# An adaptive-norm transformer layer with attention and eight experts: the first norm of two batches at another place in the schedule, experts without a lag, the first expert's slots split in halves

**Profile.** The page is one execution under the profiler, slowest core; times in us unless marked ns, Lnnn a source line. Parts: engine busy times, 40 slices in busy tenths (PEclk is TensorE's granted clock), DMA queues, the critical chain, the costliest instruction groups (busy, mean ns, idle before and its releaser), DMA issues.

```text
span 368.9 us, 6854 instructions
## 1 busy us (share of the span) xinstructions
PE 267.9 (73%) x2550; PEld 167.3 (45%) x2550; DVE 231.0 (63%) x591; ACT 154.8 (42%) x233; POOL 155.2 (42%) x204
## 2 busy tenths in 40 slices
PE   2679287685988387888988888772069999999500
PEld 2323133332345134345444433352059999999400
DVE  4747867849676635976968593177454666663316
ACT  4456045554745446446755365511025333332100
POOL 6819200336402919371404450767400555556710
PEclk9969759988899859899989998955558999999855
DMA  6069692040666232549000104200231334311166
GB/s 185 10 170 210 183 149 25 2 131 16 186 128 86 76 122 66 145 107 155 5 3 22 39 3 135 84 17 29 87 86 62 120 124 128 119 59 59 48 169 181
DMA packets 37633, 34.41 MB, mean 93 GB/s; under 512 B 4315, under 2 KB 33860, under 8 KB 37600
## 3 DMA queue, kind: packets, MB, share of 16 engines
q1 hardware_dynamic: 30712, 23.33, 26.5%
q0 software_dynamic: 3712, 9.07, 7.6%
q10 hardware_dynamic: 3176, 1.58, 1.6%
HBM read 17.27 MB, written 16.92 MB: 93 GB/s over the span
## 4 chain that ended last, share of the span: by engine, by line
PE 46%; DVE 15%; POOL 11%; issue 10%; ACT 8%; DMA 5%; SPq 3%; POOLq 1%; ACTq 0%; DVEq 0%
PE ps L929 10%; PE ps L914 7%; PE ps L841 7%; PE ps L712 7%; ACT probs L1027 3%; DVE mx L1174 3%; PE ps L720 3%; PE ps L851 3%; SPq L410 2%; DMA stack_q<-neg_t 2%; ACT probs L1062 2%; POOL slot_dram L672 1%; PE ps L763 1%; PE ps L900 1%; POOL rstd L600 1%
## 5 line engine op out<-in xcount | busy, mean ns | idle before, releaser
L1027 ACT ACTIVATE probs<-ps 128x1024 f32<-128x1024 f32 x80 | 81.2, 1023 | 73.7 <-PE ps L720 70.2
L1174 DVE TENSOR_REDUCE mx<-ps 128x2 f32<-128x768 f32 (+1 forms) x96 | 79.2, 864 | 22.4 <-PE ps L720 21.6
L681 POOL DMA_INDIRECT back_dram<-probs,dst x40 | 39.3, 983 | 49.9 <-DVE probs L1315 37.2
L841 PE MATMUL ps<-probs,v_sb 128*32 128x256 f32 (+3 forms) x512 | 52.7, 488 | 0.7 <-ACT probs L1027 0.7
L720 PE MATMUL ps<-halves 64*128 64x128 bf16 (+2 forms) x640 | 51.9, 242 | 0.0
L672 POOL DMA_INDIRECT slot_dram<-h,slot x32 | 32.4, 1011 | 41.0 <-DVE h L1275 31.9
L712 PE MATMUL ps<-stack_q,stack_k 50*128 50x512 bf16 (+3 forms) x256 | 34.0, 327 | 16.0 <-DMA stack_q<-neg_t 8.6
L1062 ACT ACTIVATE probs<-ps,b_t 128x640 f32<-128x640 f32 x32 | 25.3, 795 | 41.5 <-PE ps L914 40.7
L720 PEld LDWEIGHTS ps<-halves 64*128 64x128 bf16 x640 | 31.0, 102 | 15.0 <-issue 3.6
L929 PE MATMUL ps<-rope_s,probs 128*128 128x128 f32 x320 | 37.1, 276 | 0.2 <-ACT probs L1062 0.2
L929 PEld LDWEIGHTS ps<-rope_s,probs 128*128 128x128 f32 x320 | 36.6, 192 | 0.4 <-ACT probs L1062 0.4
(11 more groups left out here) (174 smaller groups left out, 448.1 us busy)
## 6 DMA issues: line engine op xcount, KB each, us to landing
piece_q<-piece SPq DMA_DIRECT2D x24, 128.0 KB, 2.4
piece_k<-piece SPq DMA_DIRECT2D x24, 128.0 KB
slot_dram<-empty POOLq DMA_DIRECT2D x8, 330.0 KB, 4.0
probs<-slot_dram SPq DMA_DIRECT2D x8, 330.0 KB, 3.9
stack_q<-piece_q SPq DMA_DIRECT2D x6, 384.0 KB, 6.2
stack_k<-piece_k SPq DMA_DIRECT2D x6, 384.0 KB, 10.2
back_dram<-empty POOLq DMA_DIRECT2D x8, 256.0 KB, 4.6
rope_c<-in_L_ffn_W SPq DMA_DIRECT2D x8, 256.0 KB, 3.7
```

Source lines behind the costliest of these rows:

```text
L681: pool.indirect_dma_start(back_dram[:, :], bass.IndirectOffsetOnAxis(ap=dst[:, e, n:n + 1], axis=0), y_sb[e % 2][:, n, :], None, bounds_ch ...
L841: last = nc.tensor.matmul(ps_o[VW * j:VW * (j + 1), kc * P:S], v_sb[b % 2][:, kc, h, :], probs[:, g % 2, u, a, col:col + w], start=(kc == ...
L1027: nc.scalar.activation(probs[:, g % 2, u, :, :], pair(it), ACT.Exp, scale=SCALE).then_inc(exp_done, 1)
L1174: last = nc.vector.tensor_reduce(mx[g % 2][:, :, j, tiles - 1], to[:, :, col:col + tiles * P], AX.X, ALU.max)
```

**Old kernel.**

- time, median of 3 runs (range): 369.96 us (367.35 to 371.38)
- the profiled execution's own time: 370.66 us
- its span: 368.9 us
- granted TensorE clock, mean over the span: 0.847
- busy share PE / DVE / ACT / POOL: 73% / 63% / 42% / 42%
- chain that ended last: PE 46%, DVE 15%, POOL 11%, issue 10%, ACT 8%, DMA 5%

**Reference program.**

```python
x = L0_attn_x                                   # (4, 512, 128)
mod = (_silu(L0_c) @ L0_wmod).reshape(4, 6, 1, -1)
sa, ca, ga, sb, cb, gb = (mod[:, i] for i in range(6))
...
h = _layernorm(x) * (1 + ca) + sa               # the first norm
x = x + ga * attn(h, W_Q, W_K, W_V, W_O)        # 16 heads of 8, rotary, causal softmax
h = _layernorm(x) * (1 + cb) + sb
x = x + gb * moe(h, Wr, W1, b1, W2, b2)         # 8 experts, top 2
return x

def moe(x, Wr, W1, b1, W2, b2):                 # T = 2048 tokens, capacity T * 1.25 / 8 = 320
    probs = softmax(xt @ Wr); topv, topi = top_k(probs, 2); topv = topv / sum(topv)
    onehot = one_hot(topi, E); keep = (cumsum(onehot, axis=0) <= capacity) * onehot
    w = einsum('tk,tke->te', topv, keep)
    h = gelu(einsum('td,edf->etf', xt, W1) + b1[:, None, :], approximate=False)
    y = einsum('etf,efd->etd', h, W2) + b2[:, None, :]
    return einsum('te,etd->td', w, y)
```

**Modification.** In the schedule, the statistics of the first norm of batches 2 and 3 stand 13 slots earlier, and the ScalarE activations 3 slots earlier. Among the experts, TensorE issues the output of e right behind the hidden layer of e and the transposes of e+1; VectorE's order is changed to match. In an output, the last product of tile 0 stands behind the first three of tile 1. The slots of expert 0 are cut in two halves, each with its own signal. The numbers of matmuls and of scatters stay as they are; expert 0 has three more VectorE instructions.

```diff
--- before.py
+++ after.py
@@ -118,7 +118,7 @@
     for b in range(1, B):
         g = NG * (b - 1)
         t = turn(b)
-        first = ((1, ("ln1", b)), (5, ("norm1", b)), (9, ("htr", b)), (13, ("proj", b, 0)), (17, ("proj", b, 1)))
+        first = ((-12, ("ln1", b)), (2, ("norm1", b)), (9, ("htr", b)), (13, ("proj", b, 0)), (17, ("proj", b, 1)))
         for n, it in (first if b > 1 else ()) + ((76, ("v", b)),):
             put(g, n, it)
 
@@ -388,6 +388,7 @@
                                                                           sem("base_done"))
         dve_step, pool_step = sem("dve_step"), sem("pool_step")
 
+        half_xt = sem("half_xt")
         xt_full, xt_done, w1_done = sem("xt_full"), sem("xt_done"), sem("w1_done")
         hid_full, hid_done = sem("hid_full"), sem("hid_done")
         y_full, y_done, dst_done = sem("y_full"), sem("y_done"), sem("dst_done")
@@ -902,7 +903,8 @@
 
             def hidden(e):
                 pe.wait_ge(w1_done, e + 1)
-                pe.wait_ge(xt_done, e + 1)
+                if e:
+                    pe.wait_ge(xt_done, e + 1)
 
                 products = ((w1_hi, xs_hi), (w1_hi, xs_lo), (w1_lo, xs_hi))
                 for f in range(FC):
@@ -910,6 +912,8 @@
                     if n >= 2:
                         pe.wait_ge(hid_done, n - 1)
                     for a in range(2):
+                        if n == 0:
+                            pe.wait_ge((half_xt, xt_done)[a], 1)
                         for i, (w, x) in enumerate(products):
                             last = nc.tensor.matmul(ps_hid[n % 2][:, a, :], w[e % 2][:, f * P:(f + 1) * P],
                                                     x[e % 2][:, a * HALF:(a + 1) * HALF], start=(i == 0),
@@ -922,24 +926,36 @@
                     if e and part < 2 * (e + 1):
                         pe.wait_ge(bias_done, part - 1)
                     for n in tiles:
-                        to = out_ps(e, n, n + 1)[:, 0, :]
-                        for f in range(FC):
-                            if n == 0:
+
+                        if n == 1:
+                            outputs(e, 1, range(FC - 1))
+                            pe.wait_ge(hid_done, FC * (e + 1))
+                            last = outputs(e, 0, (FC - 1,))
+                            if e == E - 1:
+                                last.then_inc(y_full, 1)
+                            last = outputs(e, 1, (FC - 1,))
+                        elif n == 0:
+                            for f in range(FC - 1):
                                 pe.wait_ge(hid_done, FC * e + f + 1)
-                            last = nc.tensor.matmul(to, hid[e % 2][:, f, n * P:(n + 1) * P], w2_sb[e % 2][:, f, :],
-                                                    start=(f == 0), stop=(f == FC - 1))
-                    last.then_inc(y_full, 1)
+                                last = outputs(e, 0, (f,))
+                        else:
+                            last = outputs(e, n, range(FC))
+                    if e < E - 1 or tiles[0]:
+                        last.then_inc(y_full, 1)
+
+            def outputs(e, n, fs):
+                for f in fs:
+                    last = nc.tensor.matmul(out_ps(e, n, n + 1)[:, 0, :], hid[e % 2][:, f, n * P:(n + 1) * P],
+                                            w2_sb[e % 2][:, f, :], start=(f == 0 and (n != 1 or e == E - 1)), stop=(f == FC - 1),
+                                            skip_group_check=True)
+                return last
 
             slots(0)
             for e in range(E):
+                hidden(e)
                 if e + 1 < E:
                     slots(e + 1)
-                if e < E - 1:
-                    hidden(e)
-                if e:
-                    output(e - 1)
-            hidden(E - 1)
-            output(E - 1)
+                output(e)
 
 
         @block.scalar
@@ -1281,9 +1297,12 @@
                     dve.wait_ge(pv_done, GROUPS)
                 if e >= 2:
                     dve.wait_ge(hid_full, FC * (e - 1))
-                link(nc.vector.tensor_scalar(xs_cut.bitcast(U32), ps_xt.bitcast(U32), HIGH, None, ALU.bitwise_and))
-                nc.vector.tensor_copy(xs_hi[e % 2][:, :], xs_cut)
-                nc.vector.tensor_tensor(xs_lo[e % 2][:, :], ps_xt, xs_cut, ALU.subtract).then_inc(xt_done, 1)
+                for part in (slice(0, HALF), slice(HALF, SLOTS)) if e == 0 else (slice(0, SLOTS),):
+                    link(nc.vector.tensor_scalar(xs_cut[:, part].bitcast(U32), ps_xt[:, part].bitcast(U32), HIGH, None,
+                                                 ALU.bitwise_and))
+                    nc.vector.tensor_copy(xs_hi[e % 2][:, part], xs_cut[:, part])
+                    nc.vector.tensor_tensor(xs_lo[e % 2][:, part], ps_xt[:, part], xs_cut[:, part], ALU.subtract
+                                            ).then_inc(xt_done if part.stop == SLOTS else half_xt, 1)
                 dve.wait_ge(xt_done, e + 1)
                 dve.wait_ge(xs_ld[e % 2], 16 * (e // 2 + 1))
                 link(nc.vector.tensor_tensor(w_both[:, :, :], xs[e % 2][:, :, D + 1:D + 1 + TOPK], choice[:, :, :], ALU.mult))
@@ -1319,13 +1338,11 @@
                 split_w1(e)
             gather(0)
             for e in range(E):
+                if 1 <= e and e + 1 < E:
+                    split_w1(e + 1)
                 if e + 1 < E:
                     gather(e + 1)
-                if 1 <= e and e + 1 < E:
-                    split_w1(e + 1)
-                if e:
-                    biased(e - 1)
-            biased(E - 1)
+                biased(e)
 
 
             dve.wait_ge(zeroed, FILLS)
```

**Forecast.** Bounds where the change acts: ScalarE, and TensorE behind it, waiting for GpSimd's offset in the norm, and the experts' start and end. 369.96 - 6 (norm) - 2.7 (experts) = 361.3 us, range 357.0 to 366.3 us.

**Outcome.** The edit saved 3.6% of the run time.

The kernel after took 356.32 us (median of 10 runs, 351.82 to 358.37), against 369.86 us for the kernel before beside it. The ratio is 0.9635 with a 95% interval of 0.9587 to 0.9684, some 13.5 us. In a second measurement it was 357.19 us against 366.93 us, a ratio of 0.9739 (0.9692 to 0.9785), 9.6 us. The kernel after differs by 0.9 us between the two, the kernel before by 2.9 us. The medians are of all executions, slow ones too, while the ratios, their intervals and the gains given with them are of the fast ones alone, so a ratio is not always the quotient of the two medians. The profiled execution took 355.31 us, with a span of 353.6 us, a mean granted clock of 0.862 and PE / DVE / ACT / POOL busy for 75% / 65% / 44% / 44% of it.

The account below looks back on a forecast made before the run.

Parts of the forecast that it names:

- 6 us from the first norm of batches 2 and 3: First norm of batches 2 and 3: statistics 13 slots earlier remove the offset wait; 6 us counted for both places.
- 2.7 us from the experts: Experts: about 1 us saved at the start and 1.75 us at the end, nothing in the middle; together 2.7 us.
- 4 us of the gain given back at later waits: Behind the norms of batches 2 and 3: later waits take part of the gain back, leaving 6 us for both.
- 8 us of ScalarE's waiting: Before the norms of batches 2 and 3: ScalarE's wait for GpSimd's offset, 2.89 and about 5 us, goes.
- up to 2 us of clock: At batches 2 and 3: up to 1 us more at each place, as TensorE's pause is short of a clock drop.
- half a cut and no transposes ahead of the hidden layer: Start of the experts: half a cut instead of a whole one and no transposes first save about 1 us.
- 1.75 us from scatters that no longer queue: End of the experts: last five scatters start with expert 7's tile 0; the last ends at 349.5 us, 1.75 us earlier.
- The middle of the experts: Between the experts' start and end: TensorE nearly always busy, 4.63 us per output, GELU and cut still hidden; no change.

**Why the prediction was too small in its main term.**

**The direction and the place were right.** The forecast was 361.3 us, 8.7 us below 369.96 us: 6 us from the first norm of batches 2 and 3 and 2.7 us from the experts. Measured were 356.32 us (13.5 us faster), just below the stated range of 357.0 to 366.3 us, and in a second measurement 357.19 us (9.6 us faster). That the second lies inside the range and near 8.7 us is partly luck, as two errors cancel: too little for the norm and too much for the experts. The main cause is the place of the norm's statistics. GpSimd's offset then is ready before ScalarE asks for it, and ScalarE's waits of 2.89 and 5.27 us are gone. With the norm moved and the experts as before the kernel took 358.77 us and, measured again, 360.43 us, ratios of 0.9792 (0.9705 to 0.9878) and 0.9825 (0.9795 to 0.9856); with the statistics alone moved it took 359.91 us (0.9804). With the experts alone changed it took 366.62 us, ratio 0.9994 (0.9962 to 1.0026).

**The step that failed: 6 us for the norm, with 4 us of the gain given back at later waits.** The forecast counted 8 us of ScalarE's waiting (2.89 us at batch 2, an estimated 5 us at batch 3) and up to 2 us of clock, and booked 6 us for it all. The waits were sized about right: the one for batch 3 was 5.27 us, and the way from the copy of values to the transposes became 4.7 us shorter there and 2.1 us at batch 2. In the traces almost nothing was given back behind them. From the copy of batch 2's values, through the place of batch 3, to the copy of batch 3's it is 57.15 us before and 49.50 us after, 7.65 us less, where the place itself had lost 7.75 us. From the copy of batch 1's values to that of batch 3's, the kernels with the old place of the norm take 109.52 and 108.64 us, those with the new one 97.33 to 98.73 us in four traces: 10 to 12 us, not 6. With the statistics alone moved it is 102.38 us, so the waits are 6 to 7 us of it. The engines take their items in one fixed order, and ScalarE and TensorE were both held by the one wait. VectorE, which had stood idle for 5.4 and 6.7 us, was behind them too, so no other engine was late once the wait had gone.

**How much of it reaches the whole time is less certain.** With the norm alone moved the whole time fell by 7.7 and by 6.4 us (the second with an interval of 5.3 to 7.5 us), not by the 10 to 12 us that the traces show between the two copies, and by itself that is near the forecast's 6 us. With the experts changed in both kernels, the norm is worth 9.4 us between separate measurements (366.62 and 357.19 us). The traces show where a part of the difference lies. The trace of the kernel before is of an execution of 370.66 us, slower than its medians of 366.93 to 369.86 us. And the kernels with the norm alone moved are slower outside the two copies: from the first exponential to the copy of batch 1's values they take 19.84 and 21.20 us, against 18.65 us before, and from the copy of batch 3's values to the last two exponentials 57.8 and 57.9 us, against 57.2 us. The rest is not located.

**The clock behind a pause was sized too low.** Up to 1 us was allowed at each place. At batch 3 TensorE's pause of 6.59 us was followed by a stretch at 0.50 (1.2 GHz), and 32 matmuls took 6.60 us; in the kernel after they took 3.63 us at 1.00. At batch 2 the same work fell from 5.10 to 3.63 us. Together that is 4.4 us where at most 2 us were allowed. That the pause is the cause is shown on the spot: with 24 and 36 needless matmuls in the two pauses, and ScalarE's waits left, both stretches took 3.63 us. In whole time that kernel took 367.44 us against 368.03 us (ratio 0.9972, 0.992 to 1.0024), so what the clock there is worth to the whole kernel is not shown. It is no fixed price either. In the kernel with the experts alone changed the pause was again 6.59 us and the stretch 5.17 us, and with the statistics alone moved the stretch still took 5.21 us behind a pause of 0.69 us, where the kernel after took 3.63 us behind 0.68 us. The Trainium skill ("TensorE: Matmul & The Clock Gate", section "What's actually happening") has the clock follow from how busy TensorE has lately been, judged on a beat that does not start with the kernel, so that the moment of a change varies. The lengths of 6.60 and 5.17 us behind the same pause of 6.59 us, and of 5.21 and 3.63 us behind pauses of 0.69 and 0.68 us, agree with that.

**The experts' 2.7 us were not there in the time.** Two parts were forecast. At the start, half a cut and no transposes ahead of the hidden layer were to give 1 us. TensorE did start the hidden layer of expert 0 earlier, 1.40 us behind the first cut instead of 3.2 us, but in the three traces of the new order it stayed at 0.50 for the first 10 us, where four of five traces of the old order reached full clock within them. The output of expert 7 then starts 71.98 us behind the first cut. In the old order it is 72.39 us with the late clock (the kernel before) and 70.69 us with the early one (the norm alone moved). So at equal clock the start gave 0.4 us and not 1 us. At the end, 1.75 us from scatters that no longer queue was right: from the start of that output to the last scatter it is 8.35 us in the new order and 9.99 us in the old one, 1.64 us less. From first cut to last scatter the new order takes 80.33 us, the old one 82.38 us with the late clock and 80.64 to 80.68 us in the four traces with the early one. At equal clock the 2.7 us are thus 2.05 us, and against the early clock 0.35 us or less. In whole time nothing was seen, with the experts alone changed (ratio 0.9994). That the new order itself brings the late clock is not shown.

**The middle of the experts was right.** No wait came in between a hidden layer, the next transposes and the output: an output takes 4.63 us in both kernels, and the turns follow at 8.86 us.

**What stays open.** The two measurements of the whole change differ (0.9635 and 0.9739), mostly in the kernel before, 369.86 and 366.93 us. And the whole change is 3.2 us faster than the moved norm alone (357.19 and 360.43 us), where the experts, the part that differs, explain 0.3 us in the traces. The rest is in attention and the routing, where the instructions are the same: one stretch of 631 matmuls takes 55.61 us at a mean clock of 1.00 in one and 57.86 us at 0.94 in the other. What makes the clock fall there was not found, so those 3 us have no shown cause.

**What to carry to other kernels.**

In a schedule with one fixed order for each engine, look for a small operation on a slow engine whose result a busy engine takes in order. Here, moving its source some items ahead removed the whole wait (2.89 and 5.27 us), and in the traces almost nothing came in its place. Book a part of such a gain for later waits only where the rows show an engine that would be late there. Price a TensorE pause as the wait and, behind it, as the next stretch of matmuls at up to half clock, with a spread: the same 32 matmuls took 3.63 to 6.60 us here. Before a term is read from one trace, compare its clock row: the same work at another clock was here worth as much (2 us) as the change to be priced. And check a gain seen between two marks of a trace against the whole time, which here moved by less (6.4 and 7.7 us for the norm alone, where the marks moved by 10 us and more).

**What the runs showed that had not been expected.**

Keeping TensorE busy through a pause repairs the clock on the spot (6.60 to 3.63 us and 5.10 to 3.63 us) and hardly moves the whole time (ratio 0.9972, 0.992 to 1.0024). And the granted clock repeats for one kernel but not between near relatives: in both traces of the norm alone the last part of attention took 57.8 and 57.9 us, in both of the whole change 55.6 us, with the same instructions. The norm's statistics alone moved, with the experts as before, took 55.6 us as well.
